# Which embedding gathers run freely and which wait for TensorE steps, in a bilinear-interaction tower

## What was changed

- `RUN_PAIRS` goes from 4 to 13, and marks now begin with pair 13 instead of pair 20: the 56 gathers of pairs 13 to 19 get marks, so there are 536 instead of 480. 22 marks were None before, 25 are now.
- In the free run, pairs 0 to 3 (`QUIET_PAIRS`) are gathered back to back as before. Pairs 4 to 12 have one pause, in front of the first gather, instead of two. `rest` is 512 columns wide instead of 256, so each pause writes twice as much.
- `SPACE_US` is 1.6 for gathers of groups 0 and 1, 1.7 for group 2, 1.85 for group 3, where it was 1.6 throughout.
- `schedule()` may now find that a pair it needs hasn't been issued; it then adds None marks.

Evaluated, the two versions of `schedule()` give lists with the same 1184 steps in another order:

| transposition of pair | after so many mains, before | after the change | first main that needs it |
|---|---|---|---|
| 9 | 40 | 40 | 40 |
| 12 | 65 | 64 | 70 |
| 13 | 74 | 76 | 82 |
| 16 | 101 | 109 | 128 |
| 19 | 127 | 139 | 180 |
| 28 | 215 | 223 | 223 |
| 29 | 225 | 229 | 229 |
| 30 | 235 | 238 | 238 |
| 31 | 240 | 247 | 247 |
| 40 | 323 | 331 | 400 |
| 60 | 507 | 528 | 600 |
| 79 | 682 | 728 | 780 |

The first new mark is m62 (pair 13). The marks of pair 29 are m221 to m226, m228, m229; of pair 30 m230, m231, m232, m234, m235, m236, r80, None; the last of pair 31 is m244, and the last of pair 28 is r74. The last gather of all has the mark m723, where it had m677.

```diff
-RUN_PAIRS = 4
+RUN_PAIRS, QUIET_PAIRS = 13, 4
...
-GATHER_US, REST_US, LAND_US, SPACE_US = 1.25, 0.55, 6.0, 1.6
+GATHER_US, REST_US, LAND_US = 1.25, 0.6, 6.0
+SPACE_US = (1.6, 1.6, 1.7, 1.85)
...
-    for m in range(PAIRS):
-        end += gathers(m) * GATHER_US + (TILES[0] // 2 * REST_US if m >= RUN_PAIRS else 0)
+    for m in range(RUN_PAIRS):
+        end += gathers(m) * GATHER_US + (REST_US if m >= QUIET_PAIRS else 0)
...
-    issued = PAIRS
+    issued = RUN_PAIRS
...
             while pair <= need:
+                while pair not in landed:
+                    marks.append(None)
+                    due = max(due, now) + GATHER_US + REST_US
+                    if len(marks) == sum(gathers(m) for m in range(RUN_PAIRS, issued + 1)):
+                        landed[issued] = due + LAND_US
+                        issued += 1
...
-                due = max(now + 1.9 * extra - 1.0, due) + SPACE_US
-            if len(marks) == sum(gathers(m) for m in range(PAIRS, issued + 1)):
+                due = max(now + 1.9 * extra - 1.0, due) + SPACE_US[issued // PAIRS]
+            if len(marks) == sum(gathers(m) for m in range(RUN_PAIRS, issued + 1)):
...
-        rest = sb("rest", [P128, 256])
+        rest = sb("rest", [P128, 512])
...
-                        mark = next(marks) if g else None
+                        mark = next(marks) if m >= RUN_PAIRS else None
...
-                        elif g or m >= RUN_PAIRS and f == 0 and t % 2 == 0:
+                        elif m >= RUN_PAIRS or m >= QUIET_PAIRS and (t, f) == (0, 0):
```

## The computation

```python
e = jnp.stack([tbl_f[ids[:, f]] for f in range(40)], axis=1)      # 2048 x 40 x 64
i_idx, j_idx = np.triu_indices(40, k=1)
viW = jnp.einsum('bpd,pde->bpe', e[:, i_idx, :], W)               # W: 780 x 64 x 64
z = jnp.einsum('bpe,bpe->bp', viW, e[:, j_idx, :])                # 2048 x 780
h = jnp.concatenate([z, dense_ctx], axis=1)                       # 2048 x 796
h = jnp.maximum(h @ W_top1 + b_top1, 0.0)                         # 512
h = jnp.maximum(h @ W_top2 + b_top2, 0.0)                         # 256
y = h @ W_top3                                                    # 1
```

## The kernel as it stood

| | us |
|---|---|
| median of 3 runs (1421.38 to 1423.50) | 1421.53 |
| the profiled execution, its own time | 1418.47 |
| its span, first to last instruction | 1416.7 |
| PE busy | 1265.5 (89%) |
| DVE busy | 989.6 (70%) |
| ACT busy | 880.7 (62%) |
| POOL busy | 624.0 (44%) |

### Its profile

How to read it: one execution, slowest core, us unless ns; L and a number is a source line. 1 busy time by engine, 2 the same in 40 slices (tenths; PEclk the granted TensorE clock), 3 DMA queues, 4 the chain that set the end, 5 groups by cost and what they waited for, 6 DMA issues and landing times.

```text
span 1416.7 us, 46045 instructions
## 1 busy us (share of the span) xinstructions
PE 1265.5 (89%) x17808; PEld 483.8 (34%) x17808; DVE 989.6 (70%) x855; ACT 880.7 (62%) x6749; POOL 624.0 (44%) x700
## 2 busy tenths in 40 slices
PE   1027788999999999999999999999999999999999
PEld 0011122233343443333333434343334333333333
DVE  0024554557898787778888777878888777799990
ACT  0004444546756387668786577778875677788871
POOL 6735344431355555555555555555555555100000
PEclk9998889999999999999999999999999999999999
DMA  4102111111222222222222222222232122212200
GB/s 154 25 16 54 32 53 34 52 50 45 69 59 77 76 62 57 75 56 77 57 76 68 68 77 58 75 51 68 71 79 77 39 78 57 65 40 60 75 21 0
DMA packets 34752, 84.45 MB, mean 60 GB/s; under 512 B 12196, under 2 KB 12708, under 8 KB 34408
## 3 DMA queue, kind: packets, MB, share of 16 engines
q1 hardware_dynamic: 14048, 60.50, 13.9%
q0 software_dynamic: 20480, 21.01, 7.5%
q10 hardware_dynamic: 8, 0.01, 0.0%
HBM read 81.47 MB, written 0.01 MB: 58 GB/s over the span
## 4 chain that ended last, share of the span: by engine, by line
PE 68%; issue 10%; DVE 9%; another core or an unknown queue 8%; ACT 4%; DVEq 0%
PE Ups L624 29%; PE Ups L620 14%; PE Zps L644 13%; PE Ups L665 7%; DVE P L564 6%; ACT PB L477 3%; DVE PB L555 2%; PE Ups L672 2%; PE Ups L606 2%; DVE zB L539 1%; PE Ups L678 0%; PE Ups L653 0%; ACT V L489 0%; ACT L489 0%
## 5 line engine op out<-in xcount | busy, mean ns | idle before, releaser
L477 ACT ACTIVATE PB<-PB 128x64 f32<-128x64 f32 x3312 | 798.7, 250 | 257.9 <-DVE PB L555 223.4
L564 DVE TENSOR_TENSOR P<-Ups,V 128x1024 f32<-128x1024 f32 x544 | 650.7, 1220 | 276.9 <-remote 153.1
L624 PE MATMUL Ups<-V,wf 64*32 64x512 f32 x8704 | 661.3, 602 | 100.9 <-ACT V L489 63.9
L477 ACT ACTIVATION_READ_ACCUMULATOR PB<-PB 128x1 f32 x3312 | 648.0, 196 | 0.5 <-issue 0.5
L459 POOL DMA_INDIRECT stage<-tbl,idx x512 | 484.6, 947 | 345.0 <-PE Ups L624 161.1
L555 DVE TENSOR_TENSOR PB<-Ups,VN 128x1024 f32<-128x1024 f32 x256 | 311.8, 1220 | 113.1 <-PE Ups L620 64.2
L620 PE MATMUL Ups<-wf,V 64*32 64x512 f32 x4096 | 347.5, 607 | 14.2 <-issue 6.6
L644 PE MATMUL Zps<-P,sel 64*32 64x512 f32 x4352 | 342.2, 596 | 2.0 <-issue 1.1
L624 PEld LDWEIGHTS Ups<-V,wf 64*32 64x32 f32 x8704 | 191.1, 107 | 420.1 <-issue 189.7
L459 POOL DMA_INDIRECT VN<-tbl,idx x128 | 121.2, 947 | 133.8 <-PE Ups L624 78.3
L620 PEld LDWEIGHTS Ups<-wf,V 64*32 64x32 f32 x4096 | 98.6, 108 | 181.9 <-issue 116.3
(11 more groups left out here) (21 smaller groups left out, 63.0 us busy)
## 6 DMA issues: line engine op xcount, KB each, us to landing
wf<-w_units SPq DMA_DIRECT2D x88, 640.0 KB
stage<-tbl,idx POOLq DMA_INDIRECT x512
VN<-tbl,idx POOLq DMA_INDIRECT x128
w1s<-w SPq DMA_DIRECT2D x1, 1792.0 KB
w2s<-w SPq DMA_DIRECT2D x1, 512.0 KB
idx<-ids SPq DMA_DIRECT2D x1, 320.0 KB, 3.0
z<-dense_t SPq DMA_DIRECT2D x4, 32.0 KB
y<-z ACTq DMA_DIRECT2D x4, 2.0 KB
```

The source lines that it names most:

```text
L477: last = act.activation(p, p, ACT.Copy, accum_out=zB[:, t, at:at + 1])
L564: dve.tensor_tensor(P[:, A_INDEX[n] % P_SLOTS, :, :rows], Ups[:, slot, :, :rows], v, ALU.mult).then_inc(mul_done, 1)
L624: last = pe.matmul(Ups[out, slot, b, :size], wf[rows, c % W_SLOTS, at + 32 * strip:at + 32 * strip + 32], V[rows, v_slot(g, field), :size] ...
```

## On the chip

Change in run time: -3.3%.

The changed kernel takes 1372.18 us (median of 4 runs, 1370.51 to 1374.03) where the kernel before took 1421.45 in the same comparison: ratio 0.9665, 95% interval 0.9644 to 0.9685. 1370 was forecast, within 1348 to 1388. The profiled execution has a span of 1368.7 us, 48.0 less than before.

The account below looks back on a forecast made before the run. PE's list of steps, started late and held by gather bursts, was taken as the bound. Terms -56.4 + 8.0 + 0 - 3 = -51.4 from 1418.47 gave 1367.1, with the median 3.1 above it 1370 us; range 1348 to 1388.

Parts of the forecast that it names:

- The bound: Whole kernel: PE's list of steps, started late, and in group 0 held by gather bursts, 64.6 us over its step sum.
- Pairs 13 to 19, -56.4: Group 0: marks remove the 64.6 us lost to bursts, marked gathers cost 6.2 and DVE 2; ends -64.6 and -44.
- Later transpositions, +8.0: Group 1: PE waits for late landings, 3.0 us at pair 29 and 5.0 at pair 30; ends 3 and 14.
- One longer pause, 0: Pairs 4 to 12: one pause instead of two leaves bursts as long; bound, five unbroken bursts lose 7 us more.
- Rival A: First stretch: the longer pause lets PE through and frees POOL's 19.00 us wait, priced at 15, 1355 us; chance 0.16.
- Wider marks, -3: Groups 2 and 3: half of the 6.9 us lost above group 1's rate goes; ends 0 and -20.
- rival D: Groups 2 and 3: the wider marks are worth 20 us instead of 3, 1353 us; chance 0.08.
- The rule against the change: Trainium skill: PE and ACT never wait on anyone, such DVE instructions don't contend with GpSimd; only 8 us of late landings.
- Rival C: Group 0: gain only in part, DVE and ACT hold PE and unbroken bursts lose their 7, 1382 us; chance 0.16.

Follow-up runs that it names:

- experiments 2 and 8: 2: wider marks alone in the kernel before, 1418.75 us, ratio 0.9911; 8: changed kernel with marks of group 0 at least 1.45 apart, 1365.45 us, ratio 0.9621.
- experiments 10 and 11: 10: changed kernel, marks of groups 0, 1 at 1.55, 512-column pause before every gather of pairs 2 to 12, 1316.99 us; 11: same with 384 columns, 1307.89 us.
- experiment 7: Kernel before, the 56 gathers of pairs 13 to 19 replaced by back-to-back POOL memsets of 880 columns; one run, 1360.77 us beside 1420.71.
- pause_each: Changed kernel with a 512-column pause in front of every gather of pairs 4 to 12, 1.76 us apart instead of 1.25; 1324.16 us, ratio 0.9248.

## Afterwards

### Why the prediction was right

- **The bound.** Right, and the cut at transpositions was the tool: PE's list, started late and held by bursts. Marks alone took 9 to 20 from some 66 to 70 us lost to 13.7.
- **Pairs 13 to 19, -56.4.** Measured -53.6. 8.2 of loss were left in the sum, 12.5 over the longer stretch are there. The excess is before the marks: 9 to 13 alone loses 5.2 with 11 gathers in it, at a clock of 0.93. Transposition 13 came at 245.5 (241 forecast) and 19 at 330.2 (325).
- **Later transpositions, +8.0.** Right in place, in which pairs wait and which don't, and in the waits (3.50 and 4.39 against 3.0 and 5.0); mis-sized as a term, 17.0. Two things were left out: behind a transposition that the next step needs, ACT's copy is bare too, and a PE that has stood works at the lower clock for a while. The bound of 14 didn't reach it.
- **One longer pause, 0.** Nearly right: +4 us alone, clear of noise but small, with 0.4 us for an unbroken burst, within the bounds. Rival A, priced at -15, did not occur.
- **Wider marks, -3.** The step that failed. "Gathers keep their number" was taken for "they keep their cost". Measured -15.7 in the profile and 14.0 alone, nearer to rival D's 20 than to 3; groups 2 and 3 lose 12.9 and 10.7 us, not 15 to 20 each. The cost of a marked gather isn't a constant: it was 0.13 us with the old marks and is 0.08 with the new. How much of that is the distance and how much the order of the steps stays open (experiments 2 and 8). No row of before had two distances.
- **The rule against the change.** Its sum, 8 us slower, was 57 us off. The memsets held PE for only 4.3 us; gathers are another thing.
- **Slips.** Rival C names 7 us for the unbroken bursts and adds 6; and pair 30 comes 3 mains later, not at least 4. Neither changes the forecast.
- **The total.** The saving in the spans was 48.0 where 51.4 were forecast: +9 for the landings, -13 for the wider marks, +3 for group 0 and +4 over the other stretches. That the mechanism of the bursts is right was shown; that the total came so close is in part luck.

### What to carry to other kernels

When indirect gathers run beside compute, look at their distance: here 72 gathers moved from 1.25 to 1.76 us apart made the kernel 4% faster with nothing else changed. There is a floor to it: once each pair is used as it lands, a wider distance only delays the landings. Cut the span at points whose place in the program is known, price the steps once in an undisturbed stretch, and read the loss per stretch; it finds both where the time is and which parts of a change cancel. When a schedule lets data land just in time, count behind each wait the whole chain to the next useful step, and the clock after it.

### What the runs showed that was not expected

Gathers 1.25 to 1.55 us apart held PE, DVE and ACT together, for tens of us beyond the gather itself: with 64 of them, 32 at 1.25 us and 32 at 1.33 on average, DVE made one product between 2 and 92 us, with 16 packed gathers its second product came at 33.5, with 32 followed by a distance of 1.76 at 61. At 1.66 and 1.76 us behind 16 packed gathers the transpositions of pairs 3 to 7 came as soon as the data (experiments 10 and 11); 1.55 behind 16 wasn't tried. The gathers themselves kept their 0.95 us on POOL throughout.

It isn't POOL being busy, by the one run of experiment 7. Neither a missing input nor a backlog of transfers is the reason. ACT's third copy waits in the program for one thing only, the transposition of pair 2. PE and the stretch around it in the kernel before:

```profile
35.50 1.09 PE L606 MATMUL Ups<-ident,VN 128*128 128x128 f32 x4 [4.56 <-DMA VN<-tbl,idx]
30.00:93.00 63.00, 2.03 (x20) 0.71 (x4) 1.30 (x2) 0.00 (x0) 43.45 (x52) 1.00 0.12 23
```

The transposition ended at 36.6 us and the copy started at 93.67, 57 us later, while the DMA engines were busy 0.12 of the time. The packets of the last of the 64 gathers, issued at 85.33, were through at 87.6. So the engine that waits went on late although the step it waits for was finished. What in the gathers does that (their descriptors, their many small packets, or their semaphore updates) wasn't tried.

The stretch between transpositions 4 and 9 still loses 27.8 us in pause_each. Most of that is the pace of the gathers: pair 9's last one starts at 127.3 us, so by the 2.5 us of the earlier trace rows its transposition could start at 129.8 at the earliest, an estimate, and did at 138.6. At most 8.8 us are left for other causes; in the waits of that stretch DVE and ACT wait for each other over the clustered "b" units, which wasn't tried either.
